# First layer's experts and router in whole fp32 from unsplit weights, second layer's weights loaded and split earlier

## What was changed

The split copies of `ffn0` go, with their work on VectorE and GpSimd. The first layer's router logits and experts are single fp32 matmuls on a whole transposed copy `xc0T` and on `ffn0_in`. The queue issues w1 and w3 ahead of ffn0. On ScalarE the high parts of w1 come before the copies of the maxima (`negmaxT`), and those of w3 before the copies of `aT`. GpSimd makes the low parts of w1 and w3 ahead of the first layer's `rstd`, and half of w2's where w3's were. VectorE mixes TAIL's experts first; TensorE makes the last group of experts (HEAD, 1) after TAIL's mixture. In the second layer the router's logits and the residual of HEAD come after the first product instead of ahead of it.

```diff
--- before.py
+++ after.py
@@ -56,7 +56,7 @@
     NORM = (1, 3)
     BY_TILE = (0, 2, 3)
 
-    PIECES0 = (slice(0, XW // 2), slice(XW // 2, W0))
+
     PIECES = (slice(0, P * ((NCH + 1) // 2)), slice(P * ((NCH + 1) // 2), EH))
 
     DVE_E = E // 2
@@ -124,7 +124,7 @@
         w2_in = sb("w2_in", [P, EH])
 
 
-        ffn0_p = [sb(f"ffn0_{s}", [P, W0], f32r) for s in ("hi", "lo")]
+
         w1_p = [sb(f"w1_{s}", [P, EH], f32r) for s in ("hi", "lo")]
         w3_p = [sb(f"w3_{s}", [P, EH], f32r) for s in ("hi", "lo")]
         w2_p = [sb(f"w2_{s}", [P, EH], f32r) for s in ("hi", "lo")]
@@ -149,7 +149,8 @@
         var_eps = sb("var_eps", [P, LNS, TILES])
         rstd = sb("rstd", [P, LNS, TILES])
         xn = {k: sb(f"xn{k}", [P, TILES, D]) for k in range(LNS) if k != NORM[0]}
-        xT_p = [[sb(f"x{k}T_{s}", [P, S], f32r) for s in ("hi", "lo")] for k in range(2)]
+        xc0T = sb("xc0T", [P, S])
+        xT_p = [sb(f"xT_{s}", [P, S], f32r) for s in ("hi", "lo")]
 
         xc = [sb(f"xc{k}", [P, TILES, D]) for k in range(2)]
         xc1T = sb("xc1T", [P, S])
@@ -228,12 +229,11 @@
         xn_ready = [sem(f"xn_ready{k}") for k in range(LNS)]
         centred = [sem(f"centred{k}") for k in range(2)]
 
-        ffn0_hi, ffn0_lo, w1_hi, w1_lo, w3_hi, w3_lo, w2_hi, w2_lo = (sem(s) for s in (
-            "ffn0_hi_s", "ffn0_lo_s", "w1_hi_s", "w1_lo_s", "w3_hi_s", "w3_lo_s", "w2_hi_s", "w2_lo_s"))
+        w1_hi, w1_lo, w3_hi, w3_lo, w2_hi, w2_lo = (sem(s) for s in (
+            "w1_hi_s", "w1_lo_s", "w3_hi_s", "w3_lo_s", "w2_hi_s", "w2_lo_s"))
 
         xT_psum = [sem(f"xT_psum{k}") for k in range(2)]
-        xT_hi = [sem(f"xT_hi_s{k}") for k in range(2)]
-        xT_lo = [sem(f"xT_lo_s{k}") for k in range(2)]
+        xc0T_ready, xT_hi, xT_lo = sem("xc0T_ready"), sem("xT_hi_s"), sem("xT_lo_s")
         logit_psum = [sem(f"logit_psum{k}") for k in range(2)]
         below_ready = [sem(f"below_ready{k}") for k in range(2)]
         ex_ready = [sem(f"ex_ready{k}") for k in range(2)]
@@ -272,9 +272,9 @@
 
             sp.wait_ge(rows_zeroed, 1)
             sp.dma_start(rows[0:1, :], bias_rows).then_inc(ld_rows, 16)
-            sp.dma_start(ffn0_in[:, :], ffn0_pack).then_inc(ld_ffn0, 16)
             sp.dma_start(w13_in[:, 0, :], w13_pack[:, 0:EH]).then_inc(ld_w1, 16)
             sp.dma_start(w13_in[:, 1, :], w13_pack[:, EH:2 * EH]).then_inc(ld_w3, 16)
+            sp.dma_start(ffn0_in[:, :], ffn0_pack).then_inc(ld_ffn0, 16)
             sp.dma_start(w2_in[:, :], w2_pack).then_inc(ld_w2, 16)
             sp.dma_start(flat(conv_w[:, :, :]), conv_pack).then_inc(ld_conv, 16)
 
@@ -327,19 +327,17 @@
             link(pool.memset(place_conv[:, :], 0.0))
             pool.memset(place_conv[0:1, P - COMP:P], 1.0).then_inc(places_ready, 1)
             pool.memset(convZ[:, :, :], 0.0).then_inc(convZ_zeroed, 1)
-            for n, at in enumerate(PIECES0):
-                low_part(ffn0_p, ffn0_in, at, ffn0_hi, ffn0_lo, n + 1)
             for n, at in enumerate(PIECES):
                 low_part(w1_p, w13_in[:, 0, :], at, w1_hi, w1_lo, n + 1)
+            for n, at in enumerate(PIECES):
+                low_part(w3_p, w13_in[:, 1, :], at, w3_hi, w3_lo, n + 1)
             deviation(1)
             pool.wait_ge(weight_ready, 1)
-            for n, at in enumerate(PIECES):
-                low_part(w3_p, w13_in[:, 1, :], at, w3_hi, w3_lo, n + 1)
+            low_part(w2_p, w2_in, PIECES[0], w2_hi, w2_lo, 1)
             deviation(2)
             deviation(3)
             pool.wait_ge(gate_ready[1], 1)
-            for n, at in enumerate(PIECES):
-                low_part(w2_p, w2_in, at, w2_hi, w2_lo, n + 1)
+            low_part(w2_p, w2_in, PIECES[1], w2_hi, w2_lo, 2)
             for c in range(NCH - LAST):
                 pool.wait_ge(hidden_hi, c + 1)
                 pool.tensor_tensor(hidden_p[lo][:, c, :], hidden[:, c, :],
@@ -350,10 +348,10 @@
             def high_part(part, whole, at, ready):
                 act.activation(part[hi][:, at], whole[:, at], ACT.Copy).then_inc(ready, 1)
 
-            def x_high(k):
+            def x_copy(k, out, ready):
                 for t in ORDER:
                     act.wait_ge(xT_psum[k], turn(t))
-                    act.activation(xT_p[k][hi][:, cols(t)], ps_xT[t][:, 0:P], ACT.Copy).then_inc(xT_hi[k], 1)
+                    act.activation(out[:, cols(t)], ps_xT[t][:, 0:P], ACT.Copy).then_inc(ready, 1)
 
             def exponentials(k):
                 act.wait_ge(below_ready[k], 1)
@@ -375,6 +373,9 @@
             for t in ORDER:
                 act.wait_ge(q_psum, turn(t))
                 act.activation(q_p[hi][:, cols(t)], ps_q[t][:, 0:P], ACT.Identity, bias=bq_col).then_inc(q_hi, 1)
+            act.wait_ge(ld_w1, 16)
+            for at in PIECES:
+                high_part(w1_p, w13_in[:, 0, :], at, w1_hi)
             act.wait_ge(negmaxT_zeroed, 1)
             for t in ORDER:
                 act.wait_ge(maxT_psum, turn(t))
@@ -382,16 +383,13 @@
             for c in range(NC4):
                 act.wait_ge(e_psum, c + 1)
                 act.activation(probsT[:, c, :], ps_scores[c][:, 0:S], ACT.Exp, scale=SCALE).then_inc(probs_ready, 1)
-            act.wait_ge(ld_w1, 16)
-            for at in PIECES:
-                high_part(w1_p, w13_in[:, 0, :], at, w1_hi)
-            for t in ORDER:
-                act.wait_ge(aT_psum, turn(t))
-                act.activation(aT[:, t, :], ps_aT[t][:, 0:P], ACT.Copy).then_inc(aT_ready, 1)
             act.wait_ge(ld_w3, 16)
             for at in PIECES:
                 high_part(w3_p, w13_in[:, 1, :], at, w3_hi)
-            x_high(0)
+            for t in ORDER:
+                act.wait_ge(aT_psum, turn(t))
+                act.activation(aT[:, t, :], ps_aT[t][:, 0:P], ACT.Copy).then_inc(aT_ready, 1)
+            x_copy(0, xc0T, xc0T_ready)
             act.wait_ge(ld_w2, 16)
             high_part(w2_p, w2_in, PIECES[0], w2_hi)
             exponentials(0)
@@ -414,7 +412,7 @@
                            ).then_inc(convZ_ready, 1)
             act.wait_ge(xcT_psum, TILES)
             act.activation(xc1T[:, :], ps_xcT[:, 0:S], ACT.Copy).then_inc(xcT_ready, 1)
-            x_high(1)
+            x_copy(1, xT_p[hi], xT_hi)
             exponentials(1)
 
             def silu(c):
@@ -476,11 +474,11 @@
                 dve.tensor_scalar(xn[k][:, t, :], v, mean_var[:, k, t, 0:1], rstd[:, k, t:t + 1],
                                   ALU.subtract, ALU.mult).then_inc(xn_ready[k], 1)
 
-            def x_low(k):
+            def x_low():
                 for t in ORDER:
-                    dve.wait_ge(xT_hi[k], turn(t))
-                    dve.tensor_tensor(xT_p[k][lo][:, cols(t)], ps_xT[t][:, 0:P], xT_p[k][hi][:, cols(t)].bitcast(f32),
-                                      ALU.subtract).then_inc(xT_lo[k], 1)
+                    dve.wait_ge(xT_hi, turn(t))
+                    dve.tensor_tensor(xT_p[lo][:, cols(t)], ps_xT[t][:, 0:P], xT_p[hi][:, cols(t)].bitcast(f32),
+                                      ALU.subtract).then_inc(xT_lo, 1)
 
             def bc(v):
                 return v.unsqueeze(2).broadcast_to([P, TILES, E])
@@ -581,9 +579,6 @@
                 dve.tensor_reduce(negmax[:, t, :], ps_max[t][:, :].rearrange("p (h k) -> p h k", h=H), AX.X, ALU.max,
                                   negate=True).then_inc(negmax_ready, 1)
 
-            dve.wait_ge(ld_ffn0, 16)
-            for at in PIECES0:
-                dve.tensor_copy(ffn0_p[hi][:, at], ffn0_in[:, at]).then_inc(ffn0_hi, 1)
             for v in (gate0T[:, :], gate1T[:, :].bitcast(f32)):
                 dve.memset(v, 0.0).then_inc(gateT_zeroed, 1)
             dve.wait_ge(masks_ready, 2)
@@ -611,7 +606,6 @@
             offset(1, slice(0, TILES))
             dve.wait_ge(bg_psum, 1)
             bias_copied = step(dve.tensor_copy(bg_all[:, :], ps_bg[:, 0:E]))
-            x_low(0)
             for t in ORDER:
                 dve.tensor_copy(x1[:, t, :], ps_o[t][:, 0:D]).then_inc(x1_ready, 1)
             after(bias_copied)
@@ -635,12 +629,14 @@
                 dve.tensor_tensor(x2[:, t, :], ps_mix[t][:, 0:D], mixed[:, t, :], ALU.add).then_inc(x2_ready, 1)
 
             for e in range(DVE_E):
-                for t in ORDER:
-                    mix(t, e)
-
+                mix(TAIL, e)
+            for e in range(DVE_E // 2):
+                mix(HEAD, e)
             second_input(TAIL)
             dve.wait_ge(x2_ready, 1)
             deviation(2, x2[:, TAIL, :], TAIL)
+            for e in range(DVE_E // 2, DVE_E):
+                mix(HEAD, e)
             second_input(HEAD)
             dve.wait_ge(x2_ready, TILES)
 
@@ -668,7 +664,7 @@
                 dve.tensor_scalar(xn[k][:, t, :], xc[1][:, t, :], rstd[:, k, t:t + 1], None, ALU.mult
                                   ).then_inc(xn_ready[k], 1)
             dve.tensor_copy(x3[:, HEAD, :], ps3[HEAD]).then_inc(x3_ready, 1)
-            x_low(1)
+            x_low()
             route(1)
 
```

(55 more changed lines are left out.)

## What the kernel has to compute

```python
def _L0_xattn_ref(q, k, v, ...):            # 16 heads of 8, softmax over the context's 32 keys
    Q, K, V = split_heads(q @ Wq + bq), split_heads(k @ Wk + bk), split_heads(v @ Wv + bv)
    attn = softmax(einsum('bhqd,bhkd->bhqk', Q, K) / sqrt(8))
    return merge_heads(einsum('bhqk,bhkd->bhqd', attn, V)) @ Wo + bo

def _L0_ffn_ref(x, We, be, Wg, bg):          # E = 8 experts of 128x128, top 2
    gates = softmax(x @ Wg + bg)
    topk_gates, topk_idx = top_k(gates, 2)
    topk_gates = topk_gates / topk_gates.sum(axis=1, keepdims=True)
    expert_out = einsum('nd,edo->neo', x, We) + be
    return sum over the two chosen of expert_out * topk_gates

# _L1_xattn_ref: a convolution over 4 context rows at a time, and shifted concatenation

def _L1_ffn_ref(x, w_router, w1, w2, w3):    # E = 8, H = 176, top 2
    expert_weights, expert_indices = top_k(softmax(x @ w_router.T), 2)
    h = silu(einsum('td,edh->eth', x, w1)) * einsum('td,edh->eth', x, w3)
    y = einsum('eth,ehd->etd', h, w2)
    return sum over the two chosen of expert_weights * y

x = x + _L0_xattn_ref(_layernorm(x), ctx, ctx, ...)     # x: (4, 512, 128), ctx: (4, 32, 128), fp32
x = x + _L0_ffn_ref(_layernorm(x), ...)
x = x + _L1_xattn_ref(ctx, _layernorm(x), ...)
x = x + _L1_ffn_ref(_layernorm(x), ...)
```

## Baseline

| | |
|---|---|
| time, median of 2 (lowest to highest) | 48.21 us (48.16 to 48.26) |
| the profiled execution's own time | 48.35 us |
| span of its slowest core (core 1) | 46.6 us |
| spans of all cores, 0 to 7 | 45.1, 46.6, 45.3, 45.4, 44.8, 44.9, 46.0, 44.2 us |
| mean granted clock of TensorE | core 1: 0.963, core 3: 0.994, all others 1.000 |
| TensorE, VectorE, ScalarE, GpSimd busy (core 1) | 88%, 70%, 52%, 60% |
| second layer's products (core 1, 30.3 to 44.0 us) | TensorE 13.67 of 13.70 us busy |
| core 1, 17.30 to 22.40 us | granted clock 0.67; 1.00 on the other seven |

### One profiled run, no edit

One profiled execution on the slowest core, in us unless ns is written; L12 is line 12 of the kernel. 1 busy time (PEld: TensorE's weight loads), 2 busy tenths in 40 slices (PEclk: granted clock), 3 DMA queues, 4 the chain that ended last, 5 costly groups with the idle time before them and its releaser, 6 DMA issues.

```text
span 46.6 us, 881 instructions; the slowest of 8 cores (44.2 to 46.6 us)
## 1 busy us (share of the span) xinstructions
PE 41.2 (88%) x277; PEld 37.2 (80%) x277; DVE 32.8 (70%) x134; ACT 24.1 (52%) x64; POOL 27.7 (60%) x39
## 2 busy tenths in 40 slices
PE   0599999899999869999999999899999999999700
PEld 0598598579999558777999897699999999999500
DVE  2957408969956998935978498798589899788000
ACT  3932243139968880748720100729968988851110
POOL 4707599019999992099904444000999999992000
PEclk9999999999999996559999999999999999999999
DMA  0494799999987200000000000000000000000002
GB/s 0 96 238 35 208 260 297 249 314 300 276 314 287 92 22 0 7 0 0 0 0 0 0 0 0 0 0 0 0 7 0 14 0 0 0 0 0 0 33 80
DMA packets 1350, 3.64 MB, mean 78 GB/s; under 512 B 169, under 2 KB 706, under 8 KB 1346
## 3 DMA queue, kind: packets, MB, share of 16 engines
q1 hardware_dynamic: 1346, 3.59, 27.6%
HBM read 3.46 MB, written 0.13 MB: 77 GB/s over the span
## 4 chain that ended last, share of the span: by engine, by line
PE 72%; DVE 14%; issue 3%; POOL 2%; ACT 2%; POOLq 0%
PE bank L701 12%; PE bank L702 12%; PE bank L705 12%; PE bank L711 8%; PE bank L845 4%; PE bank L768 4%; PE bank L920 3%; DVE var_eps L468 3%; PE bank L726 3%; DVE negmax L581 3%; POOL rstd L303 2%; DVE bn L456 2%; PE bank L748 2%; DVE xc L464 1%; PE bank L717 1%
## 5 line engine op out<-in xcount | busy, mean ns | idle before, releaser
L307 POOL TENSOR_TENSOR w_lo<-w_in,w_hi 128x768 fp32r<-128x768 f32 (+1 forms) x6 | 10.0, 1690 | 5.6 <-DVE gate_hilo L537 3.4
L303 POOL TENSOR_TENSOR rstd<-var_eps,minus_half 128x1 f32<-128x1 f32 (+1 forms) x7 | 4.0, 572 | 5.4 <-DVE var_eps L468 5.3
L711 PE MATMUL bank<-idle_operand 128*128 128x256 f32 x26 | 5.7, 365 | 1.6 <-DVE idle_operand L543 1.6
L701 PE MATMUL bank<-x1T_hi,w_hi 128*128 128x256 f32 x22 | 6.4, 291 | 0.0
L345 POOL TENSOR_TENSOR hidden_lo<-hidden,hidden_hi 128x256 fp32r<-128x256 f32 x9 | 6.3, 732 | 0.0
L705 PE MATMUL bank<-x1T_lo,w_hi 128*128 128x256 f32 x22 | 6.2, 282 | 0.0
L702 PE MATMUL bank<-x1T_hi,w_lo 128*128 128x256 f32 x22 | 6.2, 281 | 0.0
L711 PEld LDWEIGHTS bank<-idle_operand 128*128 128x128 f32 x26 | 4.6, 254 | 1.6 <-DVE idle_operand L543 1.6
L426 ACT ACTIVATE hidden_hi<-hidden 128x256 fp32r<-128x256 f32 x11 | 4.4, 416 | 1.4 <-DVE hidden L683 1.4
L683 DVE TENSOR_TENSOR hidden<-bank,gated 128x256 f32<-128x256 f32 x11 | 4.4, 419 | 0.8 <-PE bank L920 0.7
L677 DVE TENSOR_TENSOR gated<-bank,silu_h 128x256 f32<-128x256 f32 x11 | 4.3, 418 | 0.6 <-ACT silu_h L422 0.6
(11 more groups left out here) (168 smaller groups left out, 108.6 us busy)
## 6 DMA issues: line engine op xcount, KB each, us to landing
w_in<-w_pack SPq DMA_DIRECT2D x3, 704.0 KB, 11.0
ffn_in<-ffn_pack SPq DMA_DIRECT2D x1, 520.0 KB, 7.2
conv_w<-conv_pack SPq DMA_DIRECT2D x1, 256.0 KB, 12.3
vo_in<-vo_pack SPq DMA_DIRECT2D x1, 192.0 KB, 4.1
qk_in<-qk_pack SPq DMA_DIRECT2D x1, 160.0 KB, 2.4
x<-x_rows SPq DMA_DIRECT2D x1, 128.0 KB, 2.1
out<-yT SPq DMA_DIRECT2D x1, 128.0 KB, 1.8
rows<-bias_rows SPq DMA_DIRECT2D x1, 1.5 KB
```

Of the source, the lines that this page charges most:

```text
L303: pool.tensor_tensor(rstd[:, k, at], var_eps[:, k, at], minus_half[:, at], ALU.pow).then_inc(rstd_ready[k], 1)
L307: pool.tensor_tensor(part[lo][:, at], whole[:, at], part[hi][:, at].bitcast(f32), ALU.subtract).then_inc(low_ready, 1)
L701: pe.matmul(o, lhs[hi], rhs[hi], start=start, stop=False)
L711: pe.matmul(free_bank[:, 0:S], idle_operand[:, 0:P], idle_operand[:, :], start=True, stop=True)
```

## Forecast, written ahead of the run

The kernel was taken as bound by a chain mostly TensorE's, in program order. Attention, first-layer and second-layer terms brought all cores to 47.3 to 47.6 us of span against 46.6, so 49.1 us; range 47.6 to 50.4 us.

## Measured

Slower: a run takes 4.5% more time than it did.

| | before | changed |
|---|---|---|
| median time | 48.05 us (47.70 to 48.92, 10 executions) | 52.61 us (50.01 to 53.09, 11 executions) |
| ratio to before | | 1.0448, 95% interval 1.0379 to 1.0517 |
| span of the slowest core in the profile | 46.6 us | 50.3 us |
| other cores in the profile | 44.2 to 46.0 us | 47.3 to 48.4 us |

The kernel became slower. The ratio leaves out the executions in which single cores ran part of the time at half the clock; the median of 52.61 us holds them, and they were 10 of 12 executions of the changed kernel (the profiled one among them; 11 of the 12 make up the median). The other two took 50.01 and 50.27 us.

A forecast was written before the change was run, and what follows sets the result against it.

The forecast's parts named there:

- First step, the hold on ScalarE: Attention: ScalarE waits for w1 and copies its high parts, 1.47 us, before the maxima, which come 1.8 us later on core 1.
- the risk to the clock: Attention: the opposite risk, that idle time behind the late maxima costs a core its clock, 50.4 us; no own chance given.
- the loss of over 1 us that the forecast gave back: First layer, core 1: over 1 us lost before to lower clock and VectorE's 1.2 us step beside GpSimd's split is regained.
- Second step, the first layer: First layer: experts add 0.7 us, logits give back 0.4, waiting for ScalarE's weighting costs 0.4; plus 0.7 on an undisturbed core.
- Third step, the router behind the first product: Second layer: router logits and residual, moved behind the first product, leave TensorE's wait for x's split open, plus 0.4 us.
- The strongest contrary case of the forecast: Attention: w1 lands a microsecond earlier, ScalarE's hold mostly vanishes, no core loses its clock: 47.7 us; no own chance given.

## Afterwards

### Why the prediction was wrong

The direction was right: 49.1 us was forecast, slightly slower. The time was 52.61 us, outside the range of 47.6 to 50.4 us, and even the ratio of 1.045, which leaves the half clocks out, is more than twice the 1.9% forecast. Two steps failed. The forecast took the likeliest case to be that no core loses its clock, and put the loss at 1.3 us (50.4 against 49.1); it came in 10 of 12 executions and cost a core 2.2 to 3.2 us. And it gave the two new orders on TensorE 0.4 us each, 0.8 together, where they cost 1.7 to 1.85. The two executions in which no core lost its clock took 50.01 and 50.27 us, inside the range.

**Main cause of the measured outcome.** Two causes of unlike kind stand side by side. "Undisturbed cores" are those with a mean granted clock above 0.99 in all executions of a kernel.

1. The new program orders on TensorE cost every core 1.85 us by the median spans, 1.7 by the traces. Starting from the changed kernel with its loads and splits put back (undisturbed cores 47.35 us), restoring the order of the mixture gave 46.5 us, restoring the router's place gave 46.3 us, and restoring both gave 45.5 us, beside 45.3 us of before.
2. The early copies of w1 on ScalarE left TensorE standing for the maxima, up to 1.5 us, and in 10 of 12 executions at least one core then had a mean clock of 0.93; its span grew from the 48.1 us of undisturbed cores to 50.3 to 51.3 us. In the one such core that was traced, the half clock lasted some 7 us. With ten idle matmuls in that wait, and nothing else altered, no core of four executions lost its clock.

The last column gives, for the profiled execution, the time from the start of the matmul that uses the negated maxima to the end of the span, in the middle of the undisturbed cores. When a core arrives at that matmul differs by over a microsecond with its first loads; behind it the cores of one kernel mostly agree within 0.3 us.

| kernel | undisturbed cores, median span | cores with a mean clock below 0.95 | behind the maxima |
|---|---|---|---|
| before | 45.3 us | 0 of 152 | 34.4 us |
| fp32 alone | 45.5 us | 0 of 80 | 34.8 us |
| fp32, early loads and splits | 45.85 us | 4 of 80 | 34.8 us |
| fp32, new order of the mixture | 46.3 us | 0 of 80 | 35.6 us |
| fp32, new place of the router | 46.5 us | 0 of 32 | 35.7 us |
| fp32, both new orders | 47.35 us | 0 of 32 | 36.5 us |
| the whole change | 48.1 us | 14 of 96 | 36.8 us (36.5 to 37.0) |
| the whole change, the wait filled | 48.3 us | 0 of 32 | 36.4 us |

The third and the last row were measured on another chip than the first two and the fourth to sixth (before took 45.2 us there, with 0 of 104 cores below 0.95); on which one the whole change ran is not on record. So the comparison of kernels with and without early splits holds a change of chip as well; that of the third and the last row with each other and with before does not.

**First step, the hold on ScalarE: mechanism right, the consequence misjudged.** The forecast had w1 landing at 9.9 us and the maxima at 11.8, 1.8 us late on core 1. They were 1.04 us late there (11.02 against 9.98), since w1 landed at 9.20. On the cores that kept their clock TensorE waited 0 to 1.07 us for the maxima, where 0.4 to 0.9 were forecast. The failed step is the next one, the risk to the clock. Core 1 already ran 17.30 to 22.40 us at a mean clock of 0.67 in the profile of before, which was a sign that a core can lose it here, though none of the 256 core spans of before measured beside the later runs had a mean clock under 0.99. The price was too low as well: at half clock TensorE's products of V alone took 3.15 instead of 1.74 us. Core 1 did gain in the first layer, as forecast: from the first transpose to the idle matmuls behind the mixture it took 7.83 us in place of 8.96, about the loss of over 1 us that the forecast gave back. But it came to that stage 4.03 us later than before (19.44 against 15.41), not 1.8.

**Second step, the first layer: fp32's part near, the waiting undersized, GpSimd missed.** From the first transpose of the centred rows to the idle matmuls behind the mixture, core 3 took 6.86 us before (16.37 to 23.23) and 8.45 us changed (16.51 to 24.96): 1.6 us more, where 0.7 were forecast. The runs split it.

- Whole fp32 with all old orders: 7.29 us, so 0.43, against a forecast of 0.3.
- The new order of the mixture on top: 8.13 us, so 0.84, against a forecast of 0.4. The forecast counted ScalarE's first weighting as a wait, and not that TensorE afterwards runs at ScalarE's pace (eight instructions in 1.27 us, 0.89 before). VectorE's order of mixing was changed together with it; in the trace TensorE waits for ScalarE there.
- The last 0.32 was not forecast. With w3 split ahead of the first `rstd`, GpSimd is busy until 17.54 us, and VectorE's variance step, 0.18 us with fp32 alone, took 0.73 us. GpSimd makes `rstd` itself, behind its low parts, so its program order alone already puts the `rstd` at 17.64 us.

The forecast had read that same hold off core 1 before (1.2 us) and counted it as gained back, though the change lengthens what GpSimd does ahead of that step. The Trainium skill, "GPSIMD Engine Reference", section "1. Specifications", names the shared SBUF interfaces of GpSimd and VectorE and contention with VectorE's instructions in a two-port mode or with two SBUF inputs. The ends at 17.54 and 17.55 us agree with a hold; which of the two kinds the variance step is, no run here shows. The hold costs only where the new order of the mixture lays the weighting bare: with the early splits but the old orders, one core's variance step took 0.94 us, and behind the maxima it still took the 34.8 us of the others. With the new order of the mixture and the old loads, splits and router, the one core whose step was held (0.72 us) took 36.35 us behind the maxima, the others 35.6 to 35.7.

**Third step, the router behind the first product: half the size.** 0.4 us was forecast for the uncovered wait. That is there, 0.36 us between the transpose's end (30.47) and the first product (30.83). From the idle matmuls behind the mixture to the end of TensorE's work it cost 0.91 us, though: 20.46 us with the router in its new place and the old mixture, 19.55 with fp32 alone (19.59 before). TensorE alone explains 0.7 of it: from the last transpose's start to the gates' transposes it needs 4.05 us (30.13 to 34.18) against 3.38 (28.79 to 32.17) with fp32 alone, being the wait and a first product that takes 0.71 us after the standstill (0.39, 0.12 and 0.20) where 0.36 is usual. The whole of it is in ScalarE. The exponentials wait for the logits, the table load for them, and the first silu for the load, so silu starts 4.02 us after the start of that transpose (30.13 to 34.15) against 3.09 (28.79 to 31.88), 0.93 us later. TensorE's next product needs the bank that silu frees, and starts 0.44 us behind silu's start in both kernels (34.59 and 32.32). That this bank is what holds it was read from the timelines and not tried by a run of its own. The load's 1.28 us is what the Trainium skill states in "ScalarE: Activation LUTs", section "What ACT_TABLE_LOAD costs" (about 1283 ns).

**Sum.** Undisturbed cores by median span: 0.2 us for fp32, 1.85 for the two orders, 0.75 for the early loads and splits, 2.8 us together. Behind the maxima, by the traces: 0.4 us for fp32, 0.8 for the mixture, 0.9 for the router, 0.3 for GpSimd. The rest is a later start at the maxima, and it falls on the cores that come there early: that matmul started at 9.72 to 11.36 us before and at 10.46 to 11.91 changed. So the slowest core of an execution without a half clock grew by less than the median core, from 46.2 us to 48.2 and 48.5. The parts do not simply add: without the new orders the early loads and splits cost 0.35 to 0.45 us and not 0.75, in line with GpSimd's hold, which the old order hides. The strongest contrary case of the forecast, w1 landing early, its hold vanishing and no core losing its clock, half came true (9.20 us). It would not have given the 47.7 us named for it: the two executions in which no core lost its clock took 50.0 to 50.3 us, as the hold was the smaller part.

### What to carry to other kernels

Before moving a product ahead of or behind another, write down what its place was covering and who stands behind its result: here two small moves on TensorE cost 0.8 and 0.9 us, one by exposing another engine's pace, one by pushing back an exponential, a table load and the activation that frees a bank. Work put in front of a small copy on a helper engine must be priced by the whole of TensorE's standstill, and where cores differ in when their inputs land, by the core on which the gap is widest, since the clock can go there. An engine relieved of work (here GpSimd, of the split of the first layer's weights) gains nothing if the freed time is filled with other work that ends at the same critical step.

### What the hardware showed beyond the forecast

- On one core a standstill of 1.54 us was followed by 1.2 GHz from about 12.2 to 19.1 us, although TensorE was busy without a break from 11.06 to past 19 us. On another core of the same execution a standstill of 1.07 us was followed by no fall of the clock.
- The length of one standstill does not decide it alone: in the profile of before, core 1 ran at 1.2 GHz from about 17.8 to 21.2 us, and none of its standstills in the nine microseconds ahead of that was longer than 0.32 us.
- The loss of the clock here is a matter of single cores: in an execution that had it, one to four of eight cores had a mean clock of 0.93, the others 0.99 to 1.00. It was not always the same core (cores 1, 3, 4, 5, 6 and 7 all lost it in some execution).
- A product of whole fp32 over 512 columns ran in 0.89 us, against three fp32r passes in 0.70 at the same clock. Since the logits lose two of their three passes and a wait, replacing the splits of the first layer by whole fp32 was cheap: 0.2 us in the median span, 0.4 us behind the maxima.
